# Moving the next group's projections around the cross-attention of a fused decoder layer

## What was changed

Three things are reordered in `tail_and_front`. On TensorE x chunk 4 and dt of the next group go ahead of the attention's scores (before, dt stood behind the scores and x chunk 4 behind the softmax's transposes); z of tiles 0 and 1 goes between the scores and the softmax's transposes, z of tiles 2 and 3 stays behind the attention. ScalarE reads x chunk 4 out of its bank ahead of the attention instead of behind it. VectorE reads dt ahead of the softmax's maxima instead of behind them. No operation is added or removed.

```diff
@@ ScalarE, tail_and_front(g, f)
                 if f is not None:
                     raw_x(f, 2)
                     raw_x(f, 3)
+                    raw_x(f, 4)
                 attention(g)
                 if f is not None:
                     small_exp(f)
-                    raw_x(f, 4)
                     conv_act(f, 0)
                     conv_act(f, 1)
                     gate_z(f)
@@ VectorE, tail_and_front(g, f)
                     residual(f)
                     conv_taps(f, 2)
+                    dt_before(f)
                 attention_max(g)
-                if f is not None:
-                    dt_before(f)
@@ TensorE, tail_and_front(g, f)
                 block_out(g, f)
                 if f is not None:
-                    project_x(f, 2)
-                    project_x(f, 3)
+                    for c in (2, 3, 4):
+                        project_x(f, c)
+                    project_dt(f)
                 scores(g)
                 if f is not None:
-                    project_dt(f)
+                    project_z(f, (0, 1))
                 turn_probs(g)
-                if f is not None:
-                    project_x(f, 4)
                 attend(g)
                 if f is not None:
-                    project_z(f)
+                    project_z(f, (2, 3))
                 turn_xf(g)
```

## The computation

```python
# block 1 (attn): the projections that the change moves
zxbcdt = xn @ in_proj_w.T            # 2048 x 1160
z   = zxbcdt[..., :512]              # gate: silu(z), used at the end of the block
xBC = zxbcdt[..., 512:1152]          # x, B, C: causal conv of 4 taps, silu
dt  = softplus(zxbcdt[..., 1152:] + dt_bias)
y = ssd(xs * dt, dt * A, B, C) + D_skip * xs
yg = y * silu(z); yg = yg * rsqrt(mean(yg**2) + eps) * norm_w
x = x + (ln(x) + yg @ out_proj_w.T)
# block 2 (xattn): the stage around which they move
scores = ln(x) @ ctx.T               # 77 columns
x = x + softmax(scores) @ ctx
# block 3 (ffn): router softmax, top 6 of 64, experts, shared expert
x = x + moe(ln(x))
```

## The kernel as it stood

| | before |
|---|---|
| median of 3 runs (range) | 512.36 us (510.89 to 519.13) |
| the profiled execution: its own time / its span | 514.72 us / 512.9 us |
| mean granted TensorE clock | 0.882 of full speed |
| busy share PE / DVE / ACT / POOL | 81% / 54% / 42% / 44% |
| chain that ended last, by engine | PE 38%, DVE 17%, issue 12%, DMA 12%, POOL 11%, ACT 6% |

### Its profile

One profiled execution on the slowest core, in us unless ns is written; L12 is line 12 of the kernel. 1 busy time (PEld: TensorE's weight loads), 2 busy tenths in 40 slices (PEclk: granted clock), 3 DMA queues, 4 the chain that ended last, 5 costly groups with the idle time before them and its releaser, 6 DMA issues.

```text
span 512.9 us, 8108 instructions
## 1 busy us (share of the span) xinstructions
PE 413.0 (81%) x2163; PEld 287.3 (56%) x2163; DVE 274.8 (54%) x929; ACT 213.9 (42%) x579; POOL 226.4 (44%) x238
## 2 busy tenths in 40 slices
PE   1987899899999899899989899965980099999900
PEld 1345667554677665577755458854640087777600
DVE  3578626679844668874475796434521034444500
ACT  2469235474943557482545576122300022322200
POOL 3002631310544467463453744567767424545540
PEclk9999769899799989979998989995696589999965
DMA  8402630690001142100100010100006758899425
GB/s 260 137 6 71 206 128 26 202 264 19 6 1 63 43 153 72 25 1 1 43 1 2 5 24 1 41 3 3 2 3 176 249 150 263 249 267 268 83 43 123
DMA packets 37077, 47.24 MB, mean 92 GB/s; under 512 B 10184, under 2 KB 31989, under 8 KB 36561
## 3 DMA queue, kind: packets, MB, share of 16 engines
q1 hardware_dynamic: 28416, 42.38, 26.5%
q0 software_dynamic: 8624, 4.43, 5.0%
HBM read 29.07 MB, written 36.16 MB: 127 GB/s over the span
## 4 chain that ended last, share of the span: by engine, by line
PE 38%; DVE 17%; issue 12%; DMA 12%; POOL 11%; ACT 6%; POOLq 1%; DVEq 0%; SPq 0%; ACTq 0%
DMA out<-zs,tab_s 10%; PE bank L1423 6%; PE bank L1410 5%; PE bank L1532 4%; POOL expert_rows L652 4%; PE bank L1383 3%; PE bank L1523 2%; PE bank L1661 2%; PE bank L1558 2%; POOL rstd L611 2%; DVE stats L957 2%; PE bank L1598 2%; PE bank L1612 2%; PE bank L1728 1%; DVE x L1165 1%
## 5 line engine op out<-in xcount | busy, mean ns | idle before, releaser
L652 POOL DMA_INDIRECT expert_rows<-xf,slot_i x96 | 98.5, 1026 | 30.1 <-issue 27.7
L664 POOL TENSOR_TENSOR xdec<-xdt,e_end 128x512 f32<-128x512 f32 x16 | 22.8, 1423 | 72.9 <-issue 39.0
L1006 DVE SCALAR_TENSOR_TENSOR conv<-raw,conv_w_s,conv 128x512 f32<-128x512 f32 x60 | 44.8, 750 | 17.0 <-ACT conv L776 15.5
L671 POOL TENSOR_TENSOR y_off<-y_off,zs 128x512 f32<-128x512 f32 x16 | 24.1, 1503 | 49.6 <-DVE y_off L1124 49.6
L1423 PE MATMUL bank<-xnt,w_in_s 128*128 128x512 f32 x80 | 43.1, 683 | 1.0 <-ACT xnt L757 1.0
L827 ACT ACTIVATE m_s<-bank,cum 128x128 f32<-128x128 f32 x128 | 35.0, 405 | 9.8 <-PE bank L1489 9.7
L1532 PE MATMUL bank<-xdt,m_s 128*128 128x64 f32 x256 | 33.9, 290 | 2.7 <-DVE m_s L1128 2.7
L1532 PEld LDWEIGHTS bank<-xdt,m_s 128*128 128x128 f32 x256 | 33.6, 209 | 3.4 <-DVE m_s L1128 3.0
L930 ACT ACTIVATE xdec<-bank 128x256 f32<-128x256 f32 x28 | 10.8, 384 | 58.7 <-PE bank L1716 58.7
L717 POOL DMA_INDIRECT out<-zs,tab_s x13 | 20.1, 1544 | 30.0 <-DVE zs L1365 18.4
L1558 PE MATMUL bank<-w_out_s,yg_t 128*128 128x256 f32 x128 | 29.6, 379 | 0.0
(11 more groups left out here) (207 smaller groups left out, 923.5 us busy)
## 6 DMA issues: line engine op xcount, KB each, us to landing
m_s<-w_main SPq DMA_DIRECT2D x16, 496.0 KB, 4.0
expert_rows<-blank SPq DMA_DIRECT2D x8, 642.0 KB, 4.3
y_off<-expert_rows SPq DMA_DIRECT2D x22, 160.5 KB, 3.3
expert_rows<-blank SPq DMA_DIRECT2D x4, 802.5 KB, 8.6
raw<-w_main SPq DMA_DIRECT2D x6, 496.0 KB, 4.4
conv<-w_main SPq DMA_DIRECT2D x6, 496.0 KB, 3.6
x_s<-x SPq DMA_DIRECT2D x4, 512.0 KB, 3.9
out<-o_s SPq DMA_DIRECT2D x4, 512.0 KB, 2.9
```

What stands on the lines that cost most here:

```text
L652: pool.indirect_dma_start(out=rows_dram, out_offset=bass.IndirectOffsetOnAxis(ap=slot_i[:, b, t, k:k + 1], axis=0), in_=xf[:, b, t, :], in ...
L1006: dve.scalar_tensor_tensor(out=conv[:, c, :], in0=raw[:, c, j:j + GROUP], scalar=conv_w_s[:, c, j:j + 1], in1=conv[:, c, :], op0=ALU.mult, ...
```

## Timing with the edit

The kernel now needs 3.8% more time.

The changed kernel takes 532.71 us (median of 4 runs, 526.40 to 533.74) against 512.86 us before (510.89 to 519.13): ratio 1.0375, 95% interval 1.0268 to 1.0482. It is slower by nearly 4%, outside the predicted range.

What follows compares the result with a forecast made beforehand. TensorE's list was taken as most of the chain in three tails, with VectorE carrying it from the router's second maxima; these come 0.5 us sooner, 1.5 us over three tails, partly lost to the clock: 511.5 us, range 507 to 516.

Steps and rivals of the forecast that it cites:

- The opposite account: Follow-up rival for all tails: later scores and the wait cost time, clock a by-product; with the wait filled, 532 us or slightly more.
- The order of events: Three tails: scores 2.1 us later, attention within 0.3 us, router's transposes about 1 us sooner, its second maxima only 0.5.
- the clock's share: Three tails: x chunk 4 and z priced near full clock; a clock drop elsewhere takes back part of the 1.5 us gain.
- a clock that drops elsewhere: Outside the places counted: takes back part of the 1.5 us that three tails give.
- a whole pair of z tiles at half clock in each tail: Strongest way to slower: some 3.5 us per tail, 10.5 us in all, to 523 us; slower by over 2% had chance 0.04.

## Looking back

### Why the prediction was wrong

**Main cause.** The changed kernel is slower because TensorE spends more of it at half clock while it is the engine that the others wait for. Its 2,163 matmuls are the same, yet its busy time is 17.2 us longer in a span that is 18.9 us longer, and the mean granted clock is 0.853 instead of 0.882. What the runs show to bring it on in this order is a wait of 1.7 us behind the attention, in which TensorE stands still until ScalarE has done a table load, two silus of the convolution and the silu of z tile 0: take the wait away, and most of the loss goes. With the silus of z of tiles 0 and 1 pulled ahead of the convolution's, so that 0.66 us of wait are left, the kernel took 514.05 us instead of 531.38 on the same chip; with 1.7 us of useless matmuls in the wait it took 516.91 against 513.94 of the kernel before on its chip. A saving of 17 us from 3 us of waiting can't be waiting time. The opposite account, that the order costs by itself and the clock is a by-product, gave at most 3.5 us for the shorter wait and none for the filled one.

**The order of events: right at full clock.** The prediction had the scores start 2.1 us later, the attention at nearly the same time, a wait for ScalarE's silu of z tile 0 about 2 us long, and the router's transposes some 1 us sooner. In the one profiled tail of the changed kernel that ran wholly at full clock, counted from the tail's start, the scores began at 18.96 us (before 16.82), the attention at 26.85 (before 26.74), z of tile 2 waited 1.70 us, and the router's transposes began at 33.98 (before 35.33). That tail took 55.10 us against 56.27, 1.2 us less where 0.5 was forecast. But the tail before had x chunk 4 at half clock (3.37 us instead of 1.88), and that difference of 1.5 us alone covers the 1.2. So no profile of the changed kernel shows a gain that comes from the order itself. A smaller slip: by the prediction's own rows the silu of z tile 0 ends at 191.02 + 0.58 = 191.6 us, so z would have ended near 195.0 and not 194.6.

**The step that failed: the clock's share.** The prediction was 511.5 us, 507 to 516. Its sum priced x chunk 4 and z at full clock and let "a clock that drops elsewhere" take only a part of 1.5 us back. Measured, each of the three tails had 10.2 us at half clock instead of 3.4. In two of them 6.8 us lay over the scores and z of tiles 0 and 1 (5.04 us instead of 3.44 in the second tail) and 3.4 us on z of tiles 2 and 3 (5.41 instead of 3.44); in the third it was 3.4 and 6.8 us. The tails grew by 9.6 us in all. The prediction had named this way, a whole pair of z tiles at half clock in each tail, priced it at 10.5 us and given it little chance. The profile that showed x chunk 4 at half clock gave a reason for more: narrow matmuls and short waits come before it, and the change makes two such places out of one, each followed by wide matmuls. That these places are what brings the clock down is shown for the wait only.

The Trainium skill, in "TensorE: Matmul & The Clock Gate", section "HAM oscillation — how this bites in real kernels", describes a kernel in which waits of 3 to 5 us between bursts of matmuls bring the clock down again and again, so that each burst starts slow. The traces here show the same course with a wait of 1.70 us, for z behind it in five of the six profiled tails of the changed kernel, and in none of six with the wait filled or shortened.

**What was missing from the sum: the scans.** A further 10.3 us lie in the three scans behind these tails, whose code did not change (the rest of the kernel took 1.0 us less). The first one began at 131.14 us instead of 131.18; its half clock set in at 132.9 instead of 132.1 and lasted 13.7 us instead of 6.8, and the scan took 32.84 us instead of 29.27. The second had 6.8 us of half clock as before, but 8 us into the scan instead of at its start, where VectorE and ScalarE were busy all the time and TensorE was not, and took 31.85 us instead of 29.15. So the place of a half-clock stretch counts as well as its length. How the new tails lead to other stretches in the scans is not shown. The prediction treated the three tails as closed.

By the same page, section "What's actually happening", the interval over which activity is judged runs freely and does not start with the kernel, so that the transitions move from run to run. That agrees with the changed kernel with only dt moved back behind the scores, which took 512.91 to 520.82 us in five executions and 529.02 to 534.61 in six; the ten executions of the changed kernel itself, 526.25 to 533.74 us, show no such spread.

**What stays open.** The wait is not enough by itself: with the scores put ahead of x chunk 4, dt and z, the same 1.70 us wait stood in all three tails and a drop followed in one only, and the kernel took 519.11 us. Nor is it the only way to a slow execution: with all of z behind the attention there is no wait, and 2 of 12 executions still took 526.67 and 529.89 us. The mean clock alone does not give the time either: that kernel took 514.28 us in an execution at 0.874, and the one with dt moved back 534.61 us at the same 0.874. Nor was it shown why shortening the wait also made the stretch over the scores rarer (one profiled tail of three, instead of five of six), or why all ten executions of the changed kernel were slow where the variants with dt or z moved were so in some only.

### What to carry to other kernels

When an engine order is changed on TensorE, go through the new list for idle time right ahead of wide matmuls, and price each such place by what half clock would cost the matmuls that follow, with a chance, and not by the length of the idle time alone: here 1.0 us of wait per tail decided over 5.8 us per tail and scan. Where another engine sets the pace, as VectorE and ScalarE do in the first 8 us of the second scan, half clock costs little. Splitting a group of matmuls that goes through two banks in turn takes away the cover it gave to the reader of the first bank; move that reader (here ScalarE's silu) in the same change. And look at the range of executions, not at one profile: two variants here had executions both near 513 and near 530 us. Before a shorter stage is credited to an order, compare the granted clock of both profiles there.

### What the runs showed of the hardware

- The scan behind the first tail, with the same instructions, took from 28.9 to 32.9 us in the profiles, with 6.8 to 13.7 us of half clock in it. In the changed kernel the half clock set in 0.8 us later than before and lasted twice as long.
- The same 6.8 us of half clock cost the second scan 2.7 us more when it came 8 us into the scan than at its start (31.85 against 29.15 us).
- The half-clock stretches of tails and scans came in few lengths, about 3.4, 6.8, 10.2 and 13.7 us, whatever work they met.
- Extra matmuls made a kernel faster: 1.7 us of them per tail, 516.91 us with them; without them the changed kernel took 532.71 and 531.38.
- Full clock outlived a wait of 1.70 us in three profiled tails (two with the scores put first, one of the changed kernel) and not in nine (one with the scores put first, three with dt behind the scores, five of the changed kernel).
